# Four chained image layers on one core: three-window shifted copies, layer norm by pixels, group-norm sums taken from the residual adds, and a new table of places

### Which function is being tuned?

```
x = x + L0(gn(x))   # 1x1 conv q, scores q q^T over pixels, softmax over channels, attention times q
x = x + L1(gn(x))   # t = relu(gn(1x1 conv)); a 3x3 kernel per pixel and group from t; applied to a 1x1 conv of x
x = x + L2(gn(x))   # 3x3 depthwise, batch norm, relu, prune; 1x1 conv, batch norm, relu, prune
x = x + L3(gn(x))   # deformable conv: 3x3 depthwise, layer norm over channels, gelu, offsets and
                    # softmax masks of 9 taps in 16 groups, bilinear sampling of a projected image, 1x1 conv
```

### Which lines change?

Five things change.

1. Copies. Each of the 24 triples-by-shift becomes one DMA with three overlapping windows as its source and 96 partitions as its destination: 8 DMAs a layer in place of 24, the same bytes. Destination rows are now ordered channel by channel, and the depthwise weights are laid out to match.
2. Layer norm by pixels. The variance of each pixel comes from 16 matmuls with the squares as weights and one column of 1/256, so that it lies on 128 partitions x 8; VectorE adds epsilon, GpSimd raises to -0.5, VectorE spreads the result into eight diagonal matrices (128 x 1024), two matmuls turn these into rows, and VectorE multiplies from PSUM in four instructions of 512. Square root and long reciprocal are gone.
3. Whole mask. mout is the whole mask; the near mask is selected from it with one operation, so one operation of six goes.
4. Group norms of L1, L2 and L3. The additions to x also write their row sums (accum_out); ScalarE squares each half of x with a row sum of its own (`mean_squares`); TensorE averages (two small matmuls in L1, since its sums come in four parts); VectorE scales and finishes. The bn_stats stay for the first norm and the norm inside L1. The 2048-wide addition after L1 becomes two scalar_tensor_tensor of 1024.
5. All tables of places have new numbers.

```diff
-PROJECT_AT = [22.833, 40.269, 56.694, 73.895]
+PROJECT_AT = [22.029, 31.443, 61.291, 75.624]
...
                 for turn, k in enumerate(HALVES):
                     sp.wait_ge(s_norm, f * 8 + 2 * i + turn + 1)
                     for j in range(4):
-                        for dx in range(3):
-                            sp.dma_start(copies(k, j)[dx * QUAD:(dx + 1) * QUAD, :],
-                                         xp[j * QUAD:(j + 1) * QUAD, k, dx:dx + SHIFT]).then_inc(s_rep[k], 16)
+                        group = xp[j * QUAD:(j + 1) * QUAD, k, 0:SHIFT]
+                        windows = bass.AP(group.tensor, group.offset, [list(group.ap[0]), [1, 3], [1, SHIFT]])
+                        sp.dma_start(copies(k, j)[0:3 * QUAD, :], windows).then_inc(s_rep[k], 16)
...
+            def group_sums(stat, second):
+
+                pe.wait_ge(s_msq, 2 * stat)
+                mm = pe.matmul(bank(7, 4), cst_("group8"), small[:, 0:4], start=True, stop=not second)
+                if second:
+                    mm = pe.matmul(bank(7, 4), cst_("group8"), extra[:, :], start=False, stop=True)
+                mm.then_inc(s_gsum, 1)
...
-                group_stats(f * 5 + 2, 4)
+                group_sums(f * 3 + 1, True)
...
                 pe.wait_ge(s_sq, f * 2 + 2)
+                for t in range(TILES):
+                    for k in range(K):
+                        mm = pe.matmul(bank(6, 1, t), acc[:, k, t * P:(t + 1) * P], cst_("mean256")[:, 0:1],
+                                       start=(k == 0), stop=(k == K - 1))
+                mm.then_inc(s_lvar, 1)
+                yield STEP["ln"] + 3.5
+                pe.wait_ge(s_ldiag, f + 1)
                 for h in range(2):
-                    product(4 + h, lambda k: cst_("mean256"), half_of(acc, h), s_lvar)
+                    pe.matmul(bank(4 + h), cst_("mean256"), tr[:, h * HALF:(h + 1) * HALF], start=True, stop=True).then_inc(s_lrow, 1)
...
+                def group_norm(stat, start):
+
+                    yield start + 2
+                    ve.wait_ge(s_gsum, stat)
+                    link(vec.tensor_tensor(small[:, 12:16], bank(7, 4), cst_("sum_scale"), ALU.mult))
+                    variance(K)
...
                 yield STEP["gn0"]
                 ve.wait_ge(s_x, f * 16 + 16)
-                yield from group_norm(f * 5 + 1, STEP["gn0"])
+                yield from moments(lambda k, h: x[:, k, h * HALF:(h + 1) * HALF], K, f * 5 + 1, STEP["gn0"])
...
+                    total = (small if j % 2 == 0 else extra)[:, j // 2 * 2:j // 2 * 2 + 1]
                     last = vec.scalar_tensor_tensor(out=o, in0=bank(4 + j), scalar=small[:, 36 + j // 2:37 + j // 2],
-                                                    in1=o, op0=ALU.mult, op1=ALU.add)
-                last.then_inc(s_x1, 1)
-                ve.wait_ge(s_x1, f + 1)
+                                                    in1=o, op0=ALU.mult, op1=ALU.add, accum_out=total)
+                    if j % 2:
+                        last.then_inc(s_x1, 1)
+                ve.wait_ge(s_x1, f * 2 + 2)
...
-                link(vec.tensor_tensor(xflat, xflat, work[:, 0:K * N], ALU.add))
+                for k in range(K):
+                    vec.scalar_tensor_tensor(out=x[:, k, :], in0=acc[:, k, :], scalar=1.0, in1=x[:, k, :],
+                                             op0=ALU.mult, op1=ALU.add, accum_out=small[:, 2 * k:2 * k + 1]).then_inc(s_x2, 1)
+                ve.wait_ge(s_x2, f * 2 + 2)
...
                 for k in range(K):
-                    last = vec.scalar_tensor_tensor(out=x[:, k, :], in0=acc[:, k, :], scalar=small[:, 50 + k:51 + k],
-                                                    in1=x[:, k, :], op0=ALU.mult, op1=ALU.add)
-                last.then_inc(s_xmid, 1)
-                ve.wait_ge(s_xmid, f + 1)
+                    vec.scalar_tensor_tensor(out=x[:, k, :], in0=acc[:, k, :], scalar=small[:, 50 + k:51 + k],
+                                             in1=x[:, k, :], op0=ALU.mult, op1=ALU.add, accum_out=small[:, 2 * k:2 * k + 1])\
+                        .then_inc(s_xmid, 1)
+                ve.wait_ge(s_xmid, f * 2 + 2)
...
+                yield STEP["ln"] + 2.5
+                ve.wait_ge(s_lvar, f + 1)
+                vec.tensor_scalar(lnr[:, 0, :], bank(6, TILES), LN_EPS, None, ALU.add).then_inc(s_lve, 1)
+                yield STEP["ln"] + 3.2
+                ve.wait_ge(s_lrstd, f + 1)
+                vec.scalar_tensor_tensor(out=tr.rearrange("p (t n) -> p t n", t=TILES),
+                                         in0=ident.rearrange("p (o n) -> p o n", o=1).broadcast_to([P, TILES, P]), scalar=float(C),
+                                         in1=lnr[:, 1, :].rearrange("p (t o) -> p t o", o=1).broadcast_to([P, TILES, P]),
+                                         op0=ALU.mult, op1=ALU.mult).then_inc(s_ldiag, 1)
                 yield STEP["ln"] + 4
-                ve.wait_ge(s_sd, f * 2 + 2)
-                link(vec.reciprocal(tr, tr))
                 for k in range(K):
-                    vec.tensor_tensor(q[:, k, :], q[:, k, :], tr, ALU.mult).then_inc(s_xhat, 1)
+                    for h in range(2):
+                        ve.wait_ge(s_lrow, f * 2 + h + 1)
+                        o = q[:, k, h * HALF:(h + 1) * HALF]
+                        last = vec.tensor_tensor(o, o, bank(4 + h), ALU.mult)
+                    last.then_inc(s_xhat, 1)
...
                 link(vec.reciprocal(red[:, :], red[:, :]))
-                link(vec.tensor_tensor(by_tap(mask), by_tap(mask), wide, ALU.mult))
                 yield STEP["om"] + 7
                 ve.wait_ge(s_abs, f * 2 + 2)
                 link(vec.tensor_tensor(qx[:, 0:POINTS], keys[:, :], mout[:, :], ALU.max))
                 wait(ve, s_omd, f * 112)
+                link(vec.tensor_tensor(by_tap(mout[:, :]), by_tap(mask), wide, ALU.mult))
                 ve.wait_ge(s_code, f + 1)
                 link(vec.scalar_tensor_tensor(out=keys[:, :], in0=qx[:, 0:POINTS], scalar=float(REACH), in1=qx[:, POINTS:2 * POINTS],
                                               op0=ALU.is_gt, op1=ALU.mult))
-                link(vec.scalar_tensor_tensor(out=mout[:, :], in0=qx[:, 0:POINTS], scalar=float(REACH), in1=mask,
-                                              op0=ALU.is_gt, op1=ALU.mult))
-                vec.tensor_tensor(mask, mask, mout[:, :], ALU.subtract).then_inc(s_keys, 1)
+                vec.scalar_tensor_tensor(out=mask, in0=qx[:, 0:POINTS], scalar=float(REACH), in1=mout[:, :],
+                                         op0=ALU.is_le, op1=ALU.mult).then_inc(s_keys, 1)
...
+                def mean_squares(done, count, spare):
+
+                    for k in range(K):
+                        ac.wait_ge(done, count + k + 1)
+                        act.activation(work[:, (spare + k) * N:(spare + k + 1) * N], x[:, k, :], ACT.Square, scale=1 / W, accum_out=small[:, 2 * k + 1:2 * k + 2])\
+                            .then_inc(s_msq, 1)
...
+                yield STEP["L1"]
+                mean_squares(s_x1, f * 2, 0)
...
-                yield STEP["ln"] + 3
-                for h in range(2):
-                    ac.wait_ge(s_lvar, f * 2 + h + 1)
-                    act.activation(tr[:, h * HALF:(h + 1) * HALF], bank(4 + h), ACT.Sqrt, bias=cst_("eps"))\
-                        .then_inc(s_sd, 1)
...
+                yield STEP["ln"] + 3
+                po.wait_ge(s_lve, f + 1)
+                pool.tensor_tensor(lnr[:, 1, :], lnr[:, 0, :], cst_("half")[:, 0:1].broadcast_to([P, TILES]), ALU.pow)\
+                    .then_inc(s_lrstd, 1)
```

69 lines of the change are left out of this document (41 added, 28 removed).

### What did one profiled run look like?

How to read it: one execution, slowest core, us unless ns; L and a number is a source line. 1 busy time by engine, 2 the same in 40 slices (tenths; PEclk the granted TensorE clock), 3 DMA queues, 4 the chain that set the end, 5 groups by cost and what they waited for, 6 DMA issues and landing times.

```text
span 5394.9 us, 53362 instructions
## 1 busy us (share of the span) xinstructions
PE 3745.0 (69%) x19572; PEld 2021.7 (37%) x19572; DVE 3911.5 (73%) x5203; ACT 1698.0 (31%) x2273; POOL 372.0 (7%) x229
## 2 busy tenths in 40 slices
PE   5466576777767677776767777676777767677543
PEld 2232334434343343434334343434434343433332
DVE  5377786868778686877868688786868878686642
ACT  1242333324233332423333242333324233322310
POOL 0010100001010000101000010100001000000001
...
GB/s 421 90 54 87 91 111 147 71 148 117 143 99 108 147 73 151 117 140 102 108 146 72 153 117 139 102 105 141 73 159 117 130 112 96 138 85 151 117 151 89
DMA packets 656870, 663.35 MB, mean 123 GB/s; under 512 B 476064, under 2 KB 557984, under 8 KB 652640
## 3 DMA queue, kind: packets, MB, share of 16 engines
q1 hardware_dynamic: 652624, 652.48, 46.7%
...
## 4 chain that ended last, share of the span: by engine, by line
DVE 38%; PE 20%; SPq 19%; ACT 10%; issue 7%; DMA 4%; POOL 2%; DVEq 0%; POOLq 0%; ACTq 0%
SPq L450 8%; SPq L496 6%; DVE spread L1185 5%; DVE work L913 5%; DVE partial L1174 5%; DVE work L904 4%; PE ps L653 4%; PE ps L538 4%; SPq L438 4%; DVE spread L1174 3%; DMA near<-img_dram 3%; PE ps L606 2%; POOL small L1450 2%; PE ps L721 2%; DVE work L959 2%
## 5 line engine op out<-in xcount | busy, mean ns | idle before, releaser
L1414 ACT ACTIVATE partial<-spread 128x128 f32<-128x128 f32 x288 | 125.2, 435 | 1715.8 <-PE ps L723 1423.6
L606 PE MATMUL ps<-work,w2x 128*128 128x512 f32 x1152 | 550.0, 611 | 140.6 <-DVE work L904 129.5
L721 PE MATMUL ps<-spread,cst 128*128 128x448 f32 x576 | 342.8, 682 | 382.1 <-DVE spread L1185 281.8
L1185 DVE TENSOR_TENSOR spread<-spread,partial 128x1344 f32<-128x1344 f32 x384 | 598.3, 1558 | 13.2
L1174 DVE TENSOR_TENSOR partial<-haty,hatx 128x1344 f32<-128x1344 f32 x384 | 596.7, 1554 | 5.5
L1174 DVE TENSOR_TENSOR spread<-haty,hatx 128x1344 f32<-128x1344 f32 x288 | 445.4, 1556 | 157.0 <-ACT partial L1417 70.3
L904 DVE SCALAR_TENSOR_TENSOR work<-ps,cols,qx 128x512 f32<-128x512 f32 x576 | 405.3, 746 | 15.2 <-PE ps L606 5.5
L746 PE MATMUL ps<-band,near 128*16 128x96 f32 (+1 forms) x8192 | 260.8, 288 | 190.0 <-DMA near<-img_dram 142.3
L606 PEld LDWEIGHTS ps<-work,w2x 128*128 128x128 f32 x1152 | 200.9, 188 | 489.6 <-DVE work L904 373.9
L1450 POOL TENSOR_TENSOR small<-small,cst 128x2 f32<-128x2 f32 (+1 forms) x80 | 193.5, 2418 | 2702.3 <-DVE small L854 2702.3
L653 PE MATMUL ps<-wts,work 128*128 128x432 f32 x512 | 229.7, 616 | 185.4 <-ACT work L1384 185.4
...
## 6 DMA issues: line engine op xcount, KB each, us to landing
band<-taps_dram SPq DMA_DIRECT2D x512, 384.0 KB
taps_dram<-partial SPq DMA_DIRECT2D x1280, 48.0 KB
work<-xp SPq DMA_DIRECT2D x384, 132.0 KB, 2.6
near<-img_dram SPq DMA_DIRECT2D x256, 128.0 KB
qx<-xp SPq DMA_DIRECT2D x192, 132.0 KB, 2.7
...
```

The lines of the kernel that those rows point to most:

```text
L606: pe.matmul(bank(4 + i % 4), w2x[:, half, tap, :], tr[:, h * HALF:(h + 1) * HALF], start=True, stop=True).then_inc(s_w, 1)
L721: pe.matmul(bank(1, inner), ident, parts[:, 1, :], start=True, stop=False)
L1185: done = build(vec.tensor_tensor(total, total, spare, ALU.add))
```

### What were the times without the change?

| what | value |
|---|---|
| runs | 5401.31, 5384.32, 5387.67 us; median 5387.67 us |
| profiled execution | 5396.79 us, span 5394.9 us |
| PE busy | 3745.0 us (69%) |
| DVE busy | 3911.5 us (73%) |
| ACT busy | 1698.0 us (31%) |
| POOL busy | 372.0 us (7%) |
| DMA queue of SyncE | 652.48 MB, 46.7% of 16 engines |
| mean granted TensorE clock | 0.848 |

### Faster or slower?

New time over old: 0.956, so faster.

The changed kernel takes 5153.17 us (median of 4 runs, 5146.34 to 5161.16) against 5388.93 us (4 runs, 5384.32 to 5401.31): a ratio of 0.956, 95% interval 0.9538 to 0.9581. The forecast was 5150. The total is right and the steps are so in part: its eight terms brought some two thirds of the gain, and three gains that it did not have brought the rest. That the two agree to 3 us is luck.

The account below looks back on a forecast made before the run. No engine bounds it alone; the sequence of one image's layers, a 316.1 us round, does. Eight terms give 15.3 a round, over 15 rounds plus 10 some 240 us off 5396.8: 5157, forecast 5150, range 5030 to 5300.

Parts of the forecast that it names:

- Mask: One 1.36 us VectorE operation leaves the row of six, an eviction costs some back: 1.0 us a round gained.
- Start of L0: VectorE waits less for far values, turned before unit 5's sum: 1.5 us a round; x scaled later at no cost.
- the cover of 10.0 us: In L0 the last scores were done 10.0 us before VectorE read them, so x scaled later costs nothing.
- Norms of L1: L1's group norm variance 4.0 us after the additions, partly given back, 1.8 us gained; inner norm 2.0 more.
- The inner norm's 2.0: In L1's inner norm, with unit 7 moved earlier, the copy can follow its matmul: 2.0 us a round gained.
- Norm of L2: From the start of L2's addition to the variance 5.2 us instead of 6.8: 1.6 us a round gained.
- rival 2: SBUF additions with sums take twice 1.28 us, 5.1 a round on the path: 5227 us, chance 0.10.
- Copies: Fewer, wider copies with the same bytes, DMA engines already 91% busy: 0.4 us a round gained.
- Rivals 1 and 4: Copies: issue was the limit, 5055 us, chance 0.13; or wide copies run at half rate, 5560 us, chance 0.07.
- Norm of L3 to layer norm: L3's statistics 2.6 us shorter, SyncE free earlier but 16 stores ahead of the copies: 3.5 us a round together.
- Layer norm: From squares to gelu 10.5 us instead of 14.1: 3.5 us a round taken.
- Rival 3's late L0: L0's cover fails as TensorE idles and runs at 1.2 GHz, 8 us late a round: 5270 us, chance 0.16.

Follow-up runs that it names:

- the new code alone: All new code with every table of places as in the kernel before: 5368.97 us, 0.9967 of the kernel before.
- the places alone: The kernel before with only its tables of places set as in the changed kernel: 5314.45 us, 0.9842.
- keep01_late: Changed kernel with ScalarE keeping weight units 0 and 1 behind scaling x for L0 instead of ahead of it: 5154.56 us, 0.9555.
- narrow: Changed kernel with the narrow copies back, 24 DMAs of 132 KB a layer instead of 8 of 396 KB: 5171.17 us, 0.959.
- store13_behind: Changed kernel with store 12 right behind store 11 and store 13 alone behind layer 3's copies: 5095.28 us, 0.9445.
- fill_gap: Changed kernel with store 12 early, store 13 behind L3's copies, unit 17's sum ahead of the row matmuls, quarter 2's projection behind them: 5041.3 us, 0.9339.
- old_ln: Changed kernel with the layer norm's variance as before (row matmuls, square root, reciprocal), places as changed: 5179.63 us, 0.9595.
- sum17_early: Changed kernel with unit 17's weight sum moved from just ahead of the offset matmuls to ahead of the pixel variances: 5257.49 us, 0.9753.

### Why was the prediction right, step by step?

By the table's means before rounding, the forecast first:

- *Mask.* 1.0 forecast, 0.9 measured.
- *Start of L0.* 1.5 and 1.5. VectorE's wait for the turned far values fell by 1.2 in the mean (2.69 to 1.51), near the 1.5 forecast; the round shown, with 2.53, is among the worst. That the new order of turn and sum did it is not shown: the new code alone, with the old order, brings this wait to 1.29, and the places alone to 1.96. The later x was rightly costed at nothing, but the cover of 10.0 us is not what made it so: the last scores now end 2.4 us before VectorE reads them (1534.87 to 1537.25), and *keep01_late* shows that VectorE's pace holds them there.
- *Norms of L1.* 1.8 + 2.0 forecast, 2.6 measured. To the variance 4.0 us go, at 4.04 as worked out. Then 3.5 are given back, where 2.4 were taken: L1's first product opens 5.7 to 8.7 us after the variance, 7.2 in the mean, where it opened 3.8 after it. What holds it in all seven rounds is TensorE, busy with the sum and the projection that the prediction also named. The longer power, 1.96 for 0.72, costs nothing here, since x is scaled 5.0 us after the variance, before TensorE is free. The inner norm's 2.0 came: its copy follows the matmul by 0.04 us, where it came 2.03 later.
- *Norm of L2.* 1.6 and 2.0. The additions with sums run at the plain rate, and rival 2 is out.
- *Copies.* 0.4 and -0.1. Rivals 1 and 4 are out, by 238 GB/s at a DMA share of 0.94 and by *narrow*.
- *Norm of L3 to layer norm.* 3.5 forecast, 2.6 measured: 3.1 to the variance, and then 0.5 lost up to the centering. The prediction named both sides (SyncE free earlier, 16 stores now ahead) and set the stores too low. The first side was not there to be gained: the copies were issued 5.2 us after the variance in the mean before (6.6 in the round it read), and are so again when the stores are out of their way (*store13_behind*). With the stores ahead they are issued 5.2 later. The first depthwise matmul still comes 5.0 sooner, but from there to the centering it takes 5.5 longer, with the projection of 4.4 us now in it. With store 13 behind the copies 2.9 come back.
- *Layer norm.* 3.5 forecast, 0.9 measured. This is the mis-sized term. The variances were taken at 4.0 us and took 5.70, the row matmuls at 1.9 and took 3.78, at clocks of 0.62 and 0.50; these 3.6 us more are why the stretch was 13.5 in that round and not 10.5. The estimate gave the one a clock between the levels and the other the higher one, though the new form itself leaves TensorE idle 3.23 us ahead of the row matmuls; *fill_gap* brings them to 1.88. The old form, taken at 14.1, is also shorter in the new places: 12.4, with the new code around it (*old_ln*) and without (places alone). There its variance matmuls start 0.06 us after the squares (1732.16 to 1732.22), while in the kernel before they started 1.86 after them, behind a weight sum (2111.80 to 2113.66). So in the new places the 0.9 is not the new form's doing; in the old places the new form alone brings the stretch from 13.9 to 12.3.
- *Not foreseen.* The offsets, 2.5, are shown by *sum17_early* and *old_ln* to come from TensorE's work just ahead of them. The squares end 1.1 sooner behind the centering: in the rounds before ScalarE kept a weight row just ahead of them, and waited for a store to do so (7.05 us at 2108.78), while now it waits for the centering itself. L2's depthwise to its additions is 1.1 shorter; its first matmuls take 0.78 for 1.07 in the rows shown, behind an idle time of 2.57 for 3.67, but no run takes this apart.

So 10.4 of the 15.3 came from the stretches where they were forecast and 4.7 from elsewhere, and the sum fits by luck. Rival 3's late L0 did not come about. And what the text never said: its terms for the norms hold only in the new order, as code alone was worth 0.3%.
